# Causal mask and row minimum in one VectorE instruction, gate logits in the small PSUM banks, small uses placed anew

**Profiler page.** How to read it: one execution, slowest core, us unless ns; L and a number is a source line. 1 busy time by engine, 2 the same in 40 slices (tenths; PEclk the granted TensorE clock), 3 DMA queues, 4 the chain that set the end, 5 groups by cost and what they waited for, 6 DMA issues and landing times.

```text
span 660.5 us, 13631 instructions
## 1 busy us (share of the span) xinstructions
PE 607.5 (92%) x5400; PEld 409.1 (62%) x5400; DVE 432.6 (65%) x805; ACT 429.3 (65%) x1041; POOL 207.1 (31%) x183
## 2 busy tenths in 40 slices
PE   3678999899999999999999999999999999997884
PEld 1546565565767666676766757676766757665452
DVE  7589665665847666675847757575856758464577
ACT  3365756666587748865687757866687756776563
POOL 1100777826120313013130413012130331137772
PEclk9779999999999999999999999999999999998998
DMA  3704823042702646056521647056430556217223
GB/s 91 228 0 97 312 67 80 18 104 73 212 11 65 186 156 179 5 132 236 131 92 32 168 177 209 6 118 247 100 125 12 131 228 169 81 45 207 53 52 85
DMA packets 44848, 77.97 MB, mean 118 GB/s; under 512 B 7464, under 2 KB 22204, under 8 KB 44784
## 3 DMA queue, kind: packets, MB, share of 16 engines
q1 hardware_dynamic: 41712, 72.57, 37.4%
q0 software_dynamic: 3072, 4.52, 2.6%
HBM read 45.29 MB, written 8.39 MB: 81 GB/s over the span
## 4 chain that ended last, share of the span: by engine, by line
PE 64%; DVE 16%; ACT 12%; SPq 3%; issue 3%; DMA 2%; DVEq 0%
PE ps_m L743 17%; PE ps_t L688 13%; PE ps_s L671 6%; ACT probs L866 6%; PE ps_s L672 6%; DVE row_min L1154 5%; PE ps_m L619 4%; PE ps_m L752 4%; PE ps_m L783 3%; SPq L401 3%; ACT probsT L887 3%; PE ps_m L772 3%; DVE parts L1022 2%; PE ps_m L623 2%; PE ps_m L720 2%
## 5 line engine op out<-in xcount | busy, mean ns | idle before, releaser
L866 ACT ACTIVATE probs<-ps_s,row_min 128x128 f32<-128x128 f32 (+7 forms) x256 | 190.4, 744 | 205.0 <-DVE row_min L1154 204.3
L1154 DVE TENSOR_REDUCE row_min<-ps_s 128x1 f32<-128x128 f32 (+7 forms) x256 | 189.9, 751 | 42.6 <-PE ps_s L674 40.1
L688 PE MATMUL ps_t<-ident,probs 128*128 128x128 f32 x1152 | 182.3, 280 | 13.5 <-ACT probsT L887 7.9
L688 PEld LDWEIGHTS ps_t<-ident,probs 128*128 128x128 f32 x1152 | 124.5, 142 | 41.8 <-ACT probsT L887 18.0
L671 PE MATMUL ps_s<-q_hl,k_hh 128*128 128x512 f16 (+3 forms) x384 | 126.7, 330 | 14.2 <-ACT probs L866 8.2
L743 PE MATMUL ps_m<-probsT,v_sb 128*64 128x512 f32 (+3 forms) x768 | 130.9, 490 | 1.0 <-issue 1.0
L672 PE MATMUL ps_s<-q_hl,k_ll 128*128 128x512 f16 (+3 forms) x384 | 120.9, 328 | 0.0
L583 POOL CAST w_hl<-w_sb 128x1024 f16<-128x1024 f32 x32 | 33.2, 1038 | 276.2 <-PE ps_m L772 183.9
L887 ACT ACTIVATE probsT<-ps_t 128x128 f32<-128x128 f32 (+3 forms) x256 | 111.3, 435 | 2.5 <-PE ps_t L688 2.2
L743 PEld LDWEIGHTS ps_m<-probsT,v_sb 128*64 128x64 f32 x768 | 52.7, 137 | 78.4 <-issue 71.0
L1170 DVE COPY probsT<-ps_t 128x512 f32<-128x512 f32 x128 | 87.2, 682 | 6.2 <-PE ps_t L688 5.6
(11 more groups left out here) (95 smaller groups left out, 616.3 us busy)
## 6 DMA issues: line engine op xcount, KB each, us to landing
w_sb<-w2b_in SPq DMA_DIRECT2D x32, 576.0 KB, 7.4
w_sb<-w1b_in SPq DMA_DIRECT2D x32, 516.0 KB, 4.3
q_hl<-parts SPq DMA_DIRECT2D x64, 128.0 KB
k_hh<-parts SPq DMA_DIRECT2D x64, 128.0 KB
k_ll<-parts SPq DMA_DIRECT2D x64, 128.0 KB
slots_dram<-w_sb SPq DMA_DIRECT2D x4, 512.0 KB, 4.1
tok<-slots_dram SPq DMA_DIRECT2D x32, 64.0 KB, 2.2
results_dram<-y_sb SPq DMA_DIRECT2D x32, 64.0 KB, 4.9
```

What stands on the lines that cost most here:

```text
L688: last = pe.transpose(ps_t[n % 2][:, P * (j % GRP):P * (j % GRP) + P], probs[:, t % SLOTS, P * j:P * j + P], ident[:, :])
L866: act.activation(probs[:, t % SLOTS, 0:n], ps_s[t % 2][:, 0:n], ACT.Exp, bias=row_min[:, t % 4:t % 4 + 1], scale=-1.0, accum_out=row_sum[: ...
L1154: dve.tensor_reduce(row_min[:, t % 4:t % 4 + 1], ps_s[t % 2][:, 0:P * (i + 1)], AX_X, ALU.min).then_inc(min_ready, 1)
```

**Old kernel.**

| what | value |
|---|---|
| time, median of 3 runs | 660.57 us (659.89 to 661.01) |
| the profiled execution's own time | 662.64 us |
| its span in the trace | 660.5 us |
| TensorE (PE) busy | 607.5 us, 92% |
| VectorE (DVE) busy | 432.6 us, 65% |
| ScalarE (ACT) busy | 429.3 us, 65% |
| GpSimd (POOL) busy | 207.1 us, 31% |
| chain that ended last | PE 64%, DVE 16%, ACT 12% |

**Task.**

```python
xn = layernorm(x)                                   # x: (2, 1024, 128)
q, k, v = W_Q xn, W_K xn, W_V xn                    # 16 heads of 64
scores = k . q                                      # (2, 16, 1024, 1024): rows are positions of k, columns of q
masked = where(tril, scores, -1e10)                 # causal
s = W_O (softmax(masked / 8) v)
logits = xn @ gate_w + gate_b                       # 64 experts, 3 chosen, at most 64 tokens each
f = sum over the chosen of gate * (gelu(xn w1 + b1) w2 + b2)
out = x + s * silu(f)
```

**Change tried.** The mask is no longer added by a matmul. A row of 1024 bf16 values, zero but for the mask in its last 128 columns, lies in SBUF; one VectorE instruction per step adds it to the scores, writes the sum to the step's SBUF slot, and gives the row minimum. ScalarE's exp reads the slot and writes it in place. So the PSUM buffer of the scores is free after VectorE's instruction (TensorE's scores wait for `min_ready` and no longer for `exp_ready`), and the wait for the slot's transposes moves from ScalarE to VectorE. In the prologue the gate logits are computed in the two small banks, in halves, instead of in a scores buffer; the transposed x lies elsewhere, and the copies and the uses that follow are counted anew. The tables place some small uses in other steps.

```diff
-PROLOGUE_USES = 6
+PROLOGUE_USES = 8
 MIDDLE = {
-    1: [("rsum", 1, 1), ("toks", 0)], 3: [("pv", 1, 1)], ...
+    1: [("rsum", 1, 1)], 2: [("toks", 0)], 3: [("pv", 1, 1)], ...
-    13: [("v", 1, 1)], 14: [("up", 0), ("rsum", 0, 0)], 15: [("tok", 2), ("pv", 0, 0)], 16: [("out", 0, 0)],
-    17: [("rsum", 0, 1)], 19: [("up", 1), ("tok", 3)], ...
+    13: [("v", 1, 1)], 14: [("up", 0), ("rsum", 0, 0)], 15: [("tok", 2), ("pv", 0, 0)], 16: [("up", 1)],
+    17: [("rsum", 0, 1)], 19: [("out", 0, 0), ("tok", 3)], ...
...
-        ident_b = sb("ident_b", [P, P], BF16)
-        mask = sb("mask", [P, P], BF16)
+        mask_row = sb("mask_row", [P, S], BF16)
+        mask = mask_row[:, S - P:S]
...
-        xnT = probs[:, 0:2, :].rearrange("p a b -> p (a b)")
+        xnT = probsT[1][:, 0, 0:GRP, :].rearrange("p a b -> p (a b)")
...
 # TensorE, prologue
-            for t in range(TILES):
-                last = pe.matmul(ps_s[0][:, E * t:E * t + E], xnT[:, P * t:P * t + P], gate_w_sb[:, :],
-                                 start=True, stop=True)
-            last.then_inc(logits_ready, 1)
-            if fresh(pe, logits_read, 1):
-                pe.wait_ge(logits_read, 1)
+            for b in range(B):
+                if fresh(pe, misc_done[b], 3):
+                    pe.wait_ge(misc_done[b], 3)
+                if fresh(pe, xT_copied, 2 * b + 2):
+                    pe.wait_ge(xT_copied, 2 * b + 2)
+                for t in range(ROWS * b, ROWS * b + ROWS):
+                    last = pe.matmul(ps_m[b][:, E * (t % ROWS):E * (t % ROWS) + E], xnT[:, P * t:P * t + P],
+                                     gate_w_sb[:, :], start=True, stop=True)
+                last.then_inc(misc_ready, 1)
 # TensorE, scores
-                        if fresh(pe, exp_ready, p * ITEMS + t - 1):
-                            pe.wait_ge(exp_ready, p * ITEMS + t - 1)
+                        if fresh(pe, min_ready, p * ITEMS + t - 1):
+                            pe.wait_ge(min_ready, p * ITEMS + t - 1)
...
-                        last = pe.matmul(o, k_ll[b][:, h, rows], q_hl[b][:, h, cols], start=False,
-                                         stop=not has_diagonal)
-                    last = pe.matmul(ps_s[t % 2][:, P * i:n], ident_b[:, :], mask[:, :], start=False, stop=True)
+                        last = pe.matmul(o, k_ll[b][:, h, rows], q_hl[b][:, h, cols], start=False, stop=True)
 # ScalarE, exponentials (its wait for t_ready goes to VectorE)
-                    act.activation(probs[:, t % SLOTS, 0:n], ps_s[t % 2][:, 0:n], ACT.Exp,
+                    act.activation(probs[:, t % SLOTS, 0:n], probs[:, t % SLOTS, 0:n], ACT.Exp,
 # VectorE, minima
-                    dve.tensor_reduce(row_min[:, t % 4:t % 4 + 1], ps_s[t % 2][:, 0:P * (i + 1)], AX_X,
-                                      ALU.min).then_inc(min_ready, 1)
+                    dve.tensor_tensor_reduce(out=probs[:, t % SLOTS, 0:n], in0=ps_s[t % 2][:, 0:n],
+                                             in1=mask_row[:, S - n:S], scale=1.0, scalar=LARGEST, op0=ALU.add,
+                                             op1=ALU.min, accum_out=row_min[:, t % 4:t % 4 + 1]).then_inc(min_ready, 1)
```

More of the change, by code:

```diff
@@ L61 @@
 MASKED = 1e10 / 8
+LARGEST = 3e38
 SCALE = -1.0 / 8
@@ L93 @@
 MIDDLE = {
-    1: [("rsum", 1, 1), ("toks", 0)], 3: [("pv", 1, 1)], 4: [("out", 1, 1)], 5: [("q", 1, 0), ("q", 1, 1)],
+    1: [("rsum", 1, 1)], 2: [("toks", 0)], 3: [("pv", 1, 1)], 4: [("out", 1, 1)], 5: [("q", 1, 0), ("q", 1, 1)],
     7: [("down", 0), ("v", 1, 0)], 9: [("down", 1)], 11: [("k", 1, 0), ("k", 1, 1)], 12: [("down", 2), ("down", 3)],
[2 rows of a table removed]
+    13: [("v", 1, 1)], 14: [("up", 0), ("rsum", 0, 0)], 15: [("tok", 2), ("pv", 0, 0)], 16: [("up", 1)],
+    17: [("rsum", 0, 1)], 19: [("out", 0, 0), ("tok", 3)], 21: [("down", 4), ("q", 0, 0), ("q", 0, 1)],
     23: [("k", 0, 0), ("pv", 0, 1)], 24: [("up", 2)], 25: [("out", 0, 1), ("rsum", 1, 0)], 26: [("k", 0, 1)],
@@ L104 @@
     1: [("v", 1, 0)], 3: [("q", 1, 0), ("q", 1, 1)], 9: [("place", 0), ("k", 1, 0)],
[3 rows of a table removed]
-    29: [("out", 1, 0), ("out", 0, 1)], 31: [("v", 0, 1)],
[3 rows of a table added]
+    30: [("out", 1, 0)], 31: [("out", 0, 1)],
 }
 SECOND = {
-    1: [("rsum", 1, 1)], 2: [("q", 1, 0)], 4: [("q", 1, 1), ("pv", 1, 1)], 8: [("out", 1, 1)], 10: [("k", 1, 0)],
-    11: [("k", 1, 1), ("v", 1, 0)], 12: [("rsum", 0, 0)], 15: [("pv", 0, 0)], 16: [("v", 1, 1)], 17: [("toks", 0)],
-    18: [("out", 0, 0), ("rsum", 0, 1)], 19: [("up", 0), ("tok", 2)], 20: [("up", 1)],
+    1: [("rsum", 1, 1)], 2: [("q", 1, 0)], 4: [("pv", 1, 1)], 8: [("out", 1, 1)], 10: [("q", 1, 1), ("k", 1, 0)],
+    11: [("k", 1, 1)], 12: [("rsum", 0, 0)], 14: [("v", 1, 0)], 15: [("pv", 0, 0)], 16: [("v", 1, 1)],
+    17: [("toks", 0)], 18: [("out", 0, 0), ("rsum", 0, 1)], 19: [("up", 0), ("tok", 2)], 20: [("up", 1)],
     21: [("q", 0, 0), ("q", 0, 1)], 23: [("k", 0, 0), ("pv", 0, 1)], 25: [("up", 2)], 26: [("tok", 3), ("k", 0, 1)],
-    27: [("rsum", 1, 0), ("out", 0, 1)], 28: [("up", 3)], 29: [("tok", 4), ("v", 0, 0)],
-    30: [("up", 4), ("pv", 1, 0)], 31: [("v", 0, 1), ("out", 1, 0)],
+    27: [("out", 0, 1), ("rsum", 1, 0)], 28: [("up", 3)], 29: [("tok", 4), ("v", 0, 0)],
+    30: [("up", 4), ("pv", 1, 0)], 31: [("out", 1, 0), ("v", 0, 1)],
 }
 FINAL = {
[L121 to L126, removed]
+    1: [("rsum", 1, 1)], 2: [("toks", 5)], 3: [("pv", 1, 1), ("down", 0)], 4: [("down", 1)],
+    6: [("up", 5), ("down", 2), ("q", 1, 0), ("q", 1, 1)], 7: [("down", 3), ("down", 4), ("out", 1, 1)],
+    8: [("up", 6), ("down", 5)], 9: [("down", 6)], 10: [("k", 1, 0)], 12: [("k", 1, 1)], 14: [("rsum", 0, 0)],
+    15: [("v", 1, 0), ("pv", 0, 0), ("v", 1, 1)], 21: [("rsum", 0, 1)], 25: [("pv", 0, 1)],
+    27: [("out", 0, 0), ("rsum", 1, 0)], 28: [("out", 0, 1), ("pv", 1, 0)], 30: [("out", 1, 0)],
 }
@@ L280, in build @@
         xn_ready = sem("xn_ready")
-        logits_ready = sem("logits_ready")
-        logits_read = sem("logits_read")
         chosen_ready = sem("chosen_ready")
@@ L543, in _ @@
             pool.memset(ident[:, :], 0.0)
-            pool.memset(ident_b[:, :], 0.0)
+            pool.memset(mask_row[:, 0:S - P], 0.0)
             pool.memset(mask[:, :], MASKED)
@@ L551, in _ @@
             pool.affine_select(out=ident[:, :], in_=ident[:, :], **diagonal)
-            pool.affine_select(out=ident_b[:, :], in_=ident_b[:, :], **diagonal)
             pool.affine_select(out=mask[:, :], in_=mask[:, :], **above)
@@ L661, in scores @@
                             pe.wait_ge(stacked[b], 192 * (p + 1))
-                    if kind != "first" or t >= 2:
-                        if fresh(pe, exp_ready, p * ITEMS + t - 1):
-                            pe.wait_ge(exp_ready, p * ITEMS + t - 1)
+                    if kind == "first" and t < 2:
+                        if fresh(pe, xT_low, 2 * t + 2):
+                            pe.wait_ge(xT_low, 2 * t + 2)
+                        if fresh(pe, xT_copied, 2 * t + 2):
+                            pe.wait_ge(xT_copied, 2 * t + 2)
+                    else:
+                        if fresh(pe, min_ready, p * ITEMS + t - 1):
+                            pe.wait_ge(min_ready, p * ITEMS + t - 1)
                     rows = slice(P * i, P * i + P)
@@ L669, in scores @@
                         o = ps_s[t % 2][:, cols]
-                        has_diagonal = cols.stop == n
                         pe.matmul(o, k_hh[b][:, h, rows], q_hl[b][:, h, cols], start=True, stop=False)
-                        last = pe.matmul(o, k_ll[b][:, h, rows], q_hl[b][:, h, cols], start=False,
-                                         stop=not has_diagonal)
-                    last = pe.matmul(ps_s[t % 2][:, P * i:n], ident_b[:, :], mask[:, :], start=False, stop=True)
+                        last = pe.matmul(o, k_ll[b][:, h, rows], q_hl[b][:, h, cols], start=False, stop=True)
                     last.then_inc(scores_ready, 1)
@@ L839, in _, with copy_xT @@
                     deviation(1)
-            high_xT(1)
[L841 to L845, removed]
+            def copy_xT(b):
+                for i in (2 * b, 2 * b + 1):
+                    if fresh(act, xT_low, i + 1):
+                        act.wait_ge(xT_low, i + 1)
+                    act.activation(xnT[:, W4 * i:W4 * i + W4], ps_s[b][:, W4 * (i % 2):W4 * (i % 2) + W4],
+                                   ACT.Copy).then_inc(xT_copied, 1)
+            copy_xT(0)
+            high_xT(1)
             for i in range(2):
@@ L849, in _ @@
                 values(0, i, i)
+            copy_xT(1)
             def body(p, kind):
@@ L877, in chunk @@
                             wait_misc_ready(act, p, kind, ("pv", 0, g))
-                        elif kind != "first":
+                        elif kind == "first":
+                            if g == 1:
+                                if fresh(act, misc_ready, PROLOGUE_USES):
```

(29 more changed lines are left out.)

**Effect.** Change in run time: -0.92%.

The changed kernel takes 655.84 us (653.4 to 656.25, 8 runs) against 660.88 us; the ratio is 0.9908, with a 95% interval of 0.9891 to 0.9925. It is faster by some 5 to 6 us, a quarter of the forecast, and lies just inside the upper end of the range (657) but far from the 640 that was forecast.

The account below looks back on a forecast made before the run. The prediction took TensorE to set the pace in the passes (busy 80.95 of 82 us). Savings of 14 + 6 or so + 1, about 21 us, from 660.88 us gave 640 us, range 624 to 657.

Parts of the forecast that it names:

- The mask matmuls: In the passes, on TensorE: removing 256 matmuls that each hold it 0.05 to 0.055 us saves some 13 to 14 us.
- The early release of the scores buffer: In the passes: the scores buffer comes free after the minimum, no longer after the exponential, saving 6 to 10 us.
- The exponential's 6% of the chain: Share of the chain of waits through ScalarE's exponentials, about 40 us, taken as ceiling of the saving from freeing the buffer.
- ScalarE reading SBUF: In the passes: the exponential reading SBUF instead of PSUM was taken as even, no gain or cost.
- VectorE's fused instruction: In the passes: second operand and written row cost up to 0.1 us each, 3 us a pass, with 28 us to spare.
- The rival: In the passes: fused instruction takes two passes over its elements, some 0.6 us more each; kernel near 685 us; slower 0.10.
- The prologue: Before the passes: VectorE's routing sets its end; getting the earlier half of the logits may give 1 to 2 us.

**Why the prediction was wrong.**

The prediction said faster, and the kernel is faster; but it forecast some 21 us and 5 to 6 were measured. The main cause is that many steps of a pass are not paced by TensorE. They are paced by a path through VectorE and ScalarE on which the exponential lies: between two kernels that differ in a matmul of the mask's size alone, 17 of the 32 steps of a pass are no shorter without it. So the removed matmuls gave back half of their column time (6.4 us), the early release of the scores buffer gave nothing, and the exponential, 29 ns longer since it reads SBUF, took 3.3 to 4.7 us, more than half of the matmuls' gain. (Passes are told as steady passes: the mean length of the fourth to the sixth, 75.49 us before and 75.09 after.)

- **The mask matmuls, forecast 13 to 14 us: this term failed.** It was read rightly that a mask matmul holds TensorE for 0.055 us and not for the 0.22 us listed, 1.76 us a pass. That nearly all of it would show was the error; it rested on TensorE being busy 80.95 of 82 us. With a matmul of zeros of that size put back into the changed kernel, a steady pass went from 75.09 to 76.01 us and the whole from 655.84 to 662.38 us: some 6.4 us by the ratios to the kernel before, half. The other half went into TensorE's own waits: per pass its idle time was 1.48 us with that matmul and 2.02 without, and some 0.3 us more (an estimate, what is left of the 1.76) lie in short waits that are listed as busy. The row of busy time couldn't show it, since the ends of matmuls are modelled; the prediction said that it hides short waits, and used it as a bound all the same. A warning lay in the chain of waits: PE's share was 64% of it, not 92%.
- **The early release of the scores buffer, forecast 6 to 10 us: this term failed.** With the scores waiting for the exponential as before, and all else as in the changed kernel, it took 655.07 us and a pass 75.06 us: no difference. The wait itself went as forecast: TensorE waits 4.6 us for the buffer instead of the 12.5 us in that kernel. But the waits of the transposes for the copies of earlier ones rose from 18.6 to 24.1 us. The prediction named such replacement and still counted on 6 to 10 us being left. The exponential's 6% of the chain, its ceiling, was not the price of the wait: the copy of the transposes stands behind the exponential on ScalarE too (in one step of the changed kernel's trace the copy starts at 388.40 us, just as the exponential ends), and the exponential's share rose to 9%.
- **ScalarE reading SBUF, taken as even: this step failed, with the other sign.** The exponential takes 773 ns instead of 744. With the matmul in place, reading SBUF instead of PSUM alone lengthened a pass from 75.45 to 75.82 us; without the matmul from 74.63 to 75.06 us (there the mask was left out to try it), in all 3.3 to 4.7 us. A pass has 32 exponentials, 32 x 0.03 = 0.96 us, so what shows is some 40 to 45% of it. The Trainium skill's page "VectorE: DVE Perf Modes", section "The TRN2 errata — SBUF-src ops pay a fixed extra latency per instruction", gives ScalarE a fixed 224 cycles from SBUF and 172 from PSUM at 1.2 GHz, a difference of 43 ns as an estimate from that page. The trace agrees in sign, and in that the cost does not grow with the columns in proportion (398 against 369 ns at 128 columns, 1150 against 1116 at 1024); the size that it shows, 29 ns in the mean of all widths, is smaller.
- **VectorE's fused instruction, forecast at up to 0.1 us each on an engine with time to spare: the cost was right, the spare time not.** It takes 751 ns, as the minimum did. The separate reading of its accumulator (83 ns) starts 0.08 us before the instruction's listed end, so at 768 columns the exponential starts 1.00 us after the fused instruction's start and 0.99 us after the plain minimum's. But the instruction stands on the path from step to step (7% of the chain), so in the steps that this path sets, time to spare on VectorE would hardly have hidden a longer one; this is argued, no run made it longer. The kernel with the fused instruction but matmul and PSUM source of before has passes of 75.45 us, against 75.39 with the plain minimum. The rival, two passes over the elements and 685 us, did not happen.
- **The prologue, forecast 1 to 2 us from the earlier half of the logits: right, and more came beside it.** New prologue and new tables alone, with the old mask, minimum and exponential, give a ratio of 0.9957, 2.8 us. The tables' part of a steady pass is 0.10 us (75.49 to 75.39), so most of it is the prologue. In the two traces the first minimum starts 4.4 us earlier. VectorE no longer waiting for the second half of the logits gives 1.4 us of this, as forecast, and does so in every trace with the new prologue. The gate matmuls are 1.5 us shorter, at a granted clock of 1.00 instead of 0.69, and start 1.5 us earlier; neither was forecast, and the earlier start does not recur in most of the other runs.

Summed along one path by the ratios, in us of 660.9: prologue and tables -2.8, fused instruction -1.0 (inside the intervals), exponential from SBUF +3.3, early release +0.9 (inside the intervals; nothing without the matmul), matmuls out -6.4; together -6.0, as 0.9908 has it. What stays open is whether the new order of the prologue is what holds the granted clock, 0.96 in the first 46 us after the change and 0.81 before, or whether that part of the gain is chance.

**What to carry to other kernels.**

A busy share of TensorE near 100% doesn't say that removed TensorE time is won. Count the steps in which TensorE sets the pace: take the engine whose instruction opens each step (here VectorE's minimum) and see whose work ends last before the next one starts. A saving counts only in the steps where its engine sets the pace, and a cost only where its engine does; here 55 ns off TensorE showed in 15 of the 32 steps, and 29 ns onto ScalarE in 13. A wait that goes may also come back one instruction later on the same engine, as a good part of the scores' wait did before the transposes. When an operand moves from PSUM to SBUF to take work off one engine, price the reader's new source first: with the exponential left on PSUM and the mask left out, the kernel took 651.49 us, some 4 us less than the changed one.

**What the runs showed of the hardware.**

Exponentials of ScalarE out of SBUF, written in place, took 29 ns more than out of PSUM at 128 columns (398 for 369 ns) and 34 ns at 1024 (1150 for 1116), with the same destination. VectorE's instruction with two inputs, a written row and a row minimum (751 ns on average) cost no more than the reducing one (751 ns) that writes one column, and the extra reading of the accumulator, 83 ns, is almost wholly hidden (0.01 us from the instruction's start to that of the exponential, at 768 columns). A reading of ScalarE's row sums is listed with 189 ns. Without the 256 readings ScalarE was busy 416.3 us instead of 437.3, a steady pass fell from 75.09 to 74.05 us and the whole from 655.84 to 647.84 us, more than the 256 mask matmuls were worth. In the prologue the 32 gate matmuls took 5.26 us at a mean granted clock of 0.69, and 3.76 us at 1.00.
